# Windowed sums of streams one and two loaded, added on VectorE and stored; stream four's target rows gathered

## The chip, the cores and the metric

The kernel runs on one core of a Trainium2 chip. The metric is the device time of one execution in microseconds, the median of three runs. TensorE (PE) multiplies, VectorE (DVE) and ScalarE (ACT) work elementwise, GpSimd (POOL) here issues DMAs whose descriptors software writes, SyncE (SP) issues the others. Each engine works through its own instructions in order and waits on semaphores for the rest.

## The reference

A graph of 50,000 nodes with 128 features and 50,000 edges; the edges are sorted by `dst`. First three steps of message passing, then one attention layer over the same edges, both with a residual and a row normalisation:

```python
for _ in range(num_steps):                       # 3
    e = jnp.concatenate([h[src], h[dst]], axis=-1)
    e = jax.nn.relu(e @ Wm1 + bm1)
    e = e @ Wm2 + bm2
    m = jax.ops.segment_sum(e, dst, num_segments=n_nodes)
    h = jax.nn.relu(jnp.concatenate([h, m], axis=-1) @ Wn + bn)
...
score = K[src] * Q[dst] * (1.0 / np.sqrt(dh)) * Eh
s = jnp.exp(jnp.clip(jnp.sum(score, axis=-1), -5.0, 5.0))
wV = jax.ops.segment_sum(V[src] * s[:, :, None], dst, num_segments=N)
Z = jax.ops.segment_sum(s, dst, num_segments=N)
h_attn = (wV / (Z[:, :, None] + ATTN_EPS)).reshape(N, D)
h = batch_norm(x + h_attn, gamma1, beta1)
h = batch_norm(h + jax.nn.relu(h @ W1 + b1) @ W2 + b2, gamma2, beta2)
...
x = _layernorm(x + L0(x, ...)); x = _layernorm(x + L1(x, ...))
```

## The kernel before, in words

The program is a row of stages; a stage's tiles carry its letter. `start_sums` (a), three times `pass_messages` (m) with `update_nodes` (u) between, `finish_messages` (f, residual and row normalisation), `attend` (t), `finish_attention` (y), `feed_forward` (z), `finish_output` (o).

The edges are cut into four streams, each a quarter of the sorted list. A group is 128 consecutive edges of each stream, 512 edges in all, and there are 98 groups, two at a time in two sets of buffers (`b` is 0 or 1, `i` the pair, group n = 2i + b). Since `dst` is sorted, the targets of a group's 128 edges of a stream lie in a window of 1, 2, 2 or 3 chunks of 128 rows (`SPANS`), from a base row in the table `bases`. The program tests once whether all targets lie in their windows and whether windows cross, and takes the windowed form if so, else a general one.

Per group, in the windowed form of pass m: POOL gathers the 512 source rows by four indirect DMAs (`gather_rows_of`). SP reads four bases into registers and loads the four windows (8 chunks of 64 KB), and the list of offsets in a window, broadcast to all partitions. DVE compares offsets with row numbers (`find_target_rows`, `target_row`) and columns with offsets (`find_spread`, `spread`): 0/1 matrices that let PE pick target rows out of a window (`pick_targets`) and sum messages into a window (`sum_windows`). PE's step for group n is: first layer (n), transposes of the sources (n+1), picks for streams one and two (n+1), second layer (n), picks for three and four (n+1), window sums (n). ScalarE does half of the hidden layer and copies the sums from PSUM; DVE does the other half, adds the bias (`add_bias`, L1134), which the window sums wait for, and copies the picked targets. POOL adds the copied sums into the table in DRAM by four accumulating DMAs (`add_group`, L732), each group after the adds of the group before have landed.

Attention runs the same way with one more stage in flight: DVE's step for group n spreads, scores and weighs group n+1, copies the picked targets of n+2 and finds the target rows of n+3; PE's step projects n+1, turns and picks n+2, sums n. Its window sums go in three rounds over two PSUM banks. SP loads windows, edge rows and offsets of a group (`load`), in that order.

`finish_messages` and `finish_output` go by 49 blocks of 1024 rows: DVE adds the residual, takes row statistics, waits for ScalarE's root, inverts it and makes the shift; ScalarE then scales eight row pieces; POOL stores. `total` has two buffers.

The order of the work is that of the code; there is no planner.

## Time and profile before

| | us |
|---|---|
| median of three runs | 5338.3 (5337.8 to 5344.9) |
| profiled execution | 5338.3 |
| its span | 5335.5 |
| PE busy | 4548.2 (85%) |
| DMA q0 (POOL's), share of 16 engines | 43.3% |
| DMA q1 (SP's), share of 16 engines | 34.8% |
| DVE / ACT / POOL busy | 2939.0 / 1846.5 / 3161.2 |

The share of busy time is a mean over stages with different limits, so it says little here; the profile has to be read stage by stage. By the first and last matmul of each, pass m runs from 210 to 1122, from 1321 to 2232 and from 2432 to 3344 us, attention from 3618 to 4520. In the trace a float32 matmul is two instructions and a transpose is one; pitches (from start to start) are safer to read than durations, since pipelined matmuls overlap.

### The profile page before, as it was taken

What the parts mean: (1) busy time and instruction counts of PE and PEld (TensorE: products, weight loads), DVE (VectorE), ACT (ScalarE), POOL (GpSimd) and SP (SyncE); (2) the same over time, 40 slices, a digit from 0 to 9 for tenths busy, and PEclk for the clock granted to TensorE, in tenths of its full rate; (3) what the DMA queues carried; (4) which work ended last, traced back from release to release, by engine and by line L of the source; (5) the groups of instructions that cost most, each with busy time, mean ns of one, the idle gap of its engine ahead of it and who ended that gap; (6) DMA issues with size and microseconds to landing.
All of it is one profiled execution on the core that took longest, in us unless ns stands there. A gap on an engine that the chain in (4) does not pass through costs nothing. (4 is left out here: it accounts for less than half of the span.)

```text
span 5335.5 us, 118044 instructions
## 1 busy us (share of the span) xinstructions
PE 4548.2 (85%) x29424; PEld 3665.6 (69%) x29424; DVE 2939.0 (55%) x8276; ACT 1846.5 (35%) x3788; POOL 3161.2 (59%) x3430
## 2 busy tenths in 40 slices
PE   7799999987999999888999999008999998579933
PEld 7677777767777777686777777007888887544432
DVE  3354454533555555334455545675766675855577
ACT  2222222222222222232222222573444443333388
POOL 1488888832888888516888887116888887000001
PEclk9899999999999999999999999558999999989955
DMA  7799999977888888797888888577999998630357
GB/s 272 228 199 200 201 200 200 199 207 272 169 170 171 170 170 170 147 316 172 171 170 170 170 170 161 185 287 183 204 206 205 202 206 170 208 139 0 113 194 255
DMA packets 722814, 1013.90 MB, mean 190 GB/s; under 512 B 98361, under 2 KB 552470, under 8 KB 722742
## 3 DMA queue, kind: packets, MB, share of 16 engines
q0 software_dynamic: 315568, 455.80, 43.3%
q1 hardware_dynamic: 403798, 556.13, 34.8%
q10 hardware_dynamic: 3376, 1.12, 0.1%
q8 instruction: 31, 0.51, 0.0%
q14 instruction: 41, 0.34, 0.0%
HBM read 631.54 MB, written 381.12 MB: 190 GB/s over the span
## 5 line engine op out<-in xcount | busy, mean ns | idle before, releaser
L732 POOL DMA_DIRECT2D sums<-window_sums_m x1176 | 1082.6, 1410 | 154.1 <-issue 78.1
L664 POOL DMA_INDIRECT gathered_m<-sums,numbers_m x784 | 780.7, 996 | 261.4 <-issue 240.4
L1079 ACT COPY window_sums_m<-ps_sum_m 128x512 f32<-128x512 f32 x588 | 315.7, 589 | 1407.5 <-PE ps_sum_m L1020 1407.5
L1006 PE MATMUL ps_turn_m<-target_row_m,windows_m 128*128 128x128 f32 x4704 | 625.5, 276 | 0.0
L962 PE MATMUL ps_msg_m<-Wm2n_sb,hidden_m 128*128 128x128 f32 x4704 | 579.6, 276 | 2.7 <-issue 2.7
L1006 PEld LDWEIGHTS ps_turn_m<-target_row_m,windows_m 128*128 128x128 f32 x4704 | 576.6, 193 | 0.0
L1020 PE MATMUL ps_sum_m<-messages_m,spread_m 128*128 128x128 f32 x4704 | 573.6, 275 | 2.3 <-DVE messages_m L1134 2.3
L948 PE MATMUL ps_hidden_m<-turned_m,Wm_sb 128*128 128x512 f32 x1176 | 554.6, 594 | 0.0
L1134 DVE TENSOR_TENSOR messages_m<-ps_msg_m,bm2n_all 128x512 f32<-128x512 f32 x294 | 203.4, 692 | 635.4 <-PE ps_msg_m L962 635.4
L952 PE MATMUL ps_hidden_m<-turned_m,Wm_sb 128*128 128x512 f32 x1176 | 552.6, 592 | 0.0
L1020 PEld LDWEIGHTS ps_sum_m<-messages_m,spread_m 128*128 128x128 f32 x4704 | 548.9, 192 | 2.9 <-DVE messages_m L1134 2.9
L962 PEld LDWEIGHTS ps_msg_m<-Wm2n_sb,hidden_m 128*128 128x128 f32 x4704 | 547.2, 191 | 5.1 <-ACT hidden_m L1060 5.1
L1122 DVE TENSOR_SCALAR hidden_m<-ps_hidden_m,bm_col 128x512 f32<-128x512 f32 x294 | 221.1, 752 | 597.5 <-PE ps_hidden_m L952 597.5
L664 POOL DMA_INDIRECT gathered_t<-x_table,numbers_t x392 | 394.9, 1007 | 138.4 <-issue 117.7
L664 POOL DMA_INDIRECT gathered_m<-in_x_dram,numbers_m x392 | 390.7, 997 | 136.7 <-issue 124.0
L800 DVE TENSOR_SCALAR target_row_m<-offsets_m,window_row 128x128 f32<-128x128 f32 (+1 forms) x1764 | 440.5, 321 | 44.9 <-DMA offsets_m<-offset_table 44.9
L952 PEld LDWEIGHTS ps_hidden_m<-turned_m,Wm_sb 128*128 128x128 f32 x1176 | 223.4, 190 | 281.3 <-issue 281.3
L732 POOL DMA_DIRECT2D attn_sums<-window_sums_t x392 | 362.8, 1422 | 33.9 <-DMA attn_sums<-window_sums_t 18.9
L1060 ACT ACTIVATE hidden_m<-ps_hidden_m,bm_col 128x512 f32<-128x512 f32 x294 | 202.2, 688 | 432.3 <-PE ps_hidden_m L952 430.8
L811 DVE TENSOR_SCALAR spread_m<-window_col,offset_col 128x256 f32<-128x256 f32 (+2 forms) x1176 | 350.3, 372 | 0.0
L948 PEld LDWEIGHTS ps_hidden_m<-turned_m,Wm_sb 128*128 128x128 f32 x1176 | 201.8, 192 | 141.2 <-issue 141.2
L938 PEld LDWEIGHTS ps_turn_m<-ident,gathered_m 128*128 128x128 f32 x1176 | 147.4, 141 | 214.6 <-issue 153.6
(179 smaller groups left out, 7150.3 us busy)
## 6 DMA issues: line engine op xcount, KB each, us to landing
offsets_m<-offset_table SPq DMA_DIRECT2D x294, 256.0 KB
sums<-window_sums_m POOLq DMA_DIRECT2D x588, 128.0 KB
sums<-window_sums_m POOLq DMA_DIRECT2D x294, 192.0 KB
sums_in_u<-sums SPq DMA_DIRECT2D x98, 512.0 KB
sums<-new_sums_u POOLq DMA_DIRECT2D x98, 512.0 KB, 4.6
windows_m<-sums SPq DMA_DIRECT2D x392, 128.0 KB
windows_m<-sums SPq DMA_DIRECT2D x196, 192.0 KB
attn_sums<-zeros SPq DMA_DIRECT2D x99, 272.0 KB, 3.1
```

What stands on the lines that cost most here:

```text
L664: pool.indirect_dma_start(out=into, out_offset=None, in_=table, in_offset=bass.IndirectOffsetOnAxis(ap=index, axis=0)).then_inc(s["gathere ...
L732: pool.dma_start(window_of(table, bases[j], j), rows_in, accum_op=ALU.add).then_inc(s["scattered"][b][j], 16)
L800: last = dve.tensor_scalar(target_row[b][:, at:at + n * span, :].rearrange("p (n c) q -> p n c q", c=span)[:, :, c, :], offsets[b][:, some ...
L811: last = dve.tensor_scalar(spread[b][:, chunks_of(j), :].rearrange("p c q -> p (c q)"), g.window_col[:, chunks_of(j), :].rearrange("p c q ...
L948: pe.matmul(ps_hidden[m][:, :], g.Wm1_sb[:, 0, m * D:(m + 1) * D], turned[0][:, :], start=True, stop=False)
L952: pe.matmul(ps_hidden[m][:, :], g.Wm1_sb[:, 1, m * D:(m + 1) * D], turned[1][:, :], start=False, stop=True).then_inc(s["hidden_summed"][m], 1)
L962: mm = pe.matmul(ps_msg[:, j * D:(j + 1) * D], hidden[m][:, j * P:(j + 1) * P], g.Wm2n_sb[:, m, :], start=(m == 0), stop=(m == 1))
L1006: mm = pe.matmul(to, windows[b][:, FIRST[j] + c, :], target_row[b][:, FIRST[j] + c, :], start=(c == 0), stop=(c == SPANS[j] - 1))
L1020: mm = pe.matmul(ps_sum[u][:, (at + c) * D:(at + c + 1) * D], spread[b][:, FIRST[j] + c, :], messages[:, j, :], start=True, stop=True)
L1079: last = act.copy(window_sums[b][:, 4 * u:4 * u + 4, :].rearrange("p c f -> p (c f)"), ps_sum[u][:, :])
L1122: dve.tensor_scalar(hidden[1][:, :], ps_hidden[1][:, :], g.bm1_col[:, 1:2], 0.0, ALU.add, ALU.max).then_inc(s["hidden_ready"][1], 1)
L1134: dve.tensor_tensor(messages[:, :, :], ps_msg[:, :].rearrange("p (j c) -> p j c", c=D), g.bm2n_all[:, :].unsqueeze(1).broadcast_to([P, TIL ...
```

## The change

Streams one and two no longer use accumulating DMAs. SP loads the present sums of their windows (a band of 1 + 2 chunks) into `bands`, DVE adds PSUM and band, and ScalarE's DMA queue stores the result. SP may load a band only after the stores of the group before have landed. Streams three and four still go through POOL's accumulating DMAs. The target rows of stream four are gathered by a fifth indirect DMA and transposed, in place of a 3-chunk window, its comparison matrix and six matmul instructions. The offsets that are compared are 16-bit, so their load is half as large. In `finish_messages` the next block's residual is added before the shift is found, in `finish_output` half of it, and POOL takes three of the eight row pieces there. The test for crossing windows now spans groups. The diff, cut:

```diff
-PICKED = (0, 1, 2, 3)
+PICKED = (0, 1, 2)
 FETCHED = tuple(j for j in range(TILES) if j not in PICKED)
 GATHERS = TILES + len(FETCHED)
+PICK_CHUNKS = sum(SPANS[j] for j in PICKED)
+RETURNED = (0, 1)
+ACCUMULATED = tuple(j for j in range(TILES) if j not in RETURNED)
+RETURN_CHUNKS = sum(SPANS[j] for j in RETURNED)
+LAG = 4
...
+            dve.tensor_scalar(near_offsets[0:G, :], offsets[0:G, :], -1.0, float(WINDOW), ALU.max,
+                              ALU.min).then_inc(near_ready, 1)
...
     def add_group(i, b):
-        bases = [pool.value_load(g.bases[0:1, bass.ds(i * 2 * TILES + b * TILES + j, 1)], min_val=0,
-                                 max_val=g.N - WINDOW) for j in range(TILES)]
+        bases = {j: load_base(g, pool, i, b, j) for j in ACCUMULATED}
         pool.wait_ge(s["result_ready"][b], i + runs + 1)
 
-        wait_for_scatters(s, pool, 1 - b, i + runs + b)
+        wait_for_scatters(s, pool, 1 - b, i + runs + b, ACCUMULATED)
         gate(g, pool)
-        for j in range(TILES):
+        for j in ACCUMULATED:
...
+def load_bands(g, s, sp, runs, i, b, table, bands):
+
+
+    bases = {j: load_base(g, sp, i, b, j) for j in RETURNED}
+    wait_for_scatters(s, sp, 1 - b, i + runs + b, RETURNED)
+    gate(g, sp)
+    for j in RETURNED:
+        sp.dma_start(bands[b][:, chunks_of(j), :].rearrange("p c f -> p (c f)"), window_of(table, bases[j], j)
+                     ).then_inc(s["bands_loaded"][b], 16)
+
+
+def return_bands(g, s, act, runs, i, b, bases, window):
+
+
+    act.wait_ge(s["bands_added"][b], i + runs + 1)
+    gate(g, act)
+    for j in RETURNED:
+        table, rows_in = window(b, j)
+        act.dma_start(window_of(table, bases[j], j), rows_in).then_inc(s["scattered"][b][j], 16)
...
+                def step(i, b, with_bands):
+                    load_offsets(g, s, sp, runs, i, b, g.near_table, near_offsets, "target_rows_found")
+                    load_windows(g, s, sp, runs, i, b, table, windows)
+                    zero(i, b)
+                    if with_bands:
+                        load_bands(g, s, sp, runs, i - 1, b, g.sums[k % 2], bands)
...
-                if tiles[-1] == TILES - 1:
+                if 2 in tiles:
                     mm.then_inc(s["target_rows_picked"][b], 1)
...
+                pe.wait_ge(s["bands_added"][1 - b], i + runs + b)
+                for j in parts[0] + parts[1] + parts[2]:
                     u, at = place_of(j)
...
-                        pick_targets(*then, [0, 1])
+                        pick_targets(*then, [0, 1, 3])
                     second_layer(i, b)
                     if not last:
-                        pick_targets(*then, [2, 3])
+                        pick_targets(*then, [2])
                     sum_windows(i, b)
...
-                wait_for_scatters(s, act, b, i + runs)
+                bases = {j: load_base(g, act, i, b, j) for j in RETURNED}
+                wait_for_scatters(s, act, b, i + runs, ACCUMULATED)
                 act.wait_ge(s["combined"], (i + runs) * 2 + b + 1)
-                for u in range(2):
-                    last = act.copy(window_sums[b][:, 4 * u:4 * u + 4, :].rearrange("p c f -> p (c f)"),
-                                    ps_sum[u][:, :])
+                for j in ACCUMULATED:
+                    u, at = place_of(j)
+                    last = act.copy(window_sums[b][:, chunks_in_sums(j), :].rearrange("p c f -> p (c f)"),
+                                    ps_sum[u][:, at * D:(at + SPANS[j]) * D])
                 last.then_inc(s["result_ready"][b], 1)
+                return_bands(g, s, act, runs, i, b, bases, window_result_of)
...
+            def add_bands(i, b):
+                dve.wait_ge(s["bands_loaded"][b], (i + runs + 1) * 16 * len(RETURNED))
+                dve.wait_ge(s["combined"], (i + runs) * 2 + b + 1)
+                dve.tensor_tensor(window_sums[b][:, 0:RETURN_CHUNKS, :].rearrange("p c f -> p (c f)"),
+                                  ps_sum[0][:, 0:RETURN_CHUNKS * D],
+                                  bands[b][:, :, :].rearrange("p c f -> p (c f)"),
+                                  ALU.add).then_inc(s["bands_added"][b], 1)
...
+                    add_bands(i, b)
+                    if remain > 0:
                         find_spread(g, s, dve, runs, i + b, 1 - b, spread,
                                     lambda: dve.wait_ge(s["combined"], (i + runs) * 2 + b))
                     if remain > 1:
-                        find_target_rows(g, s, dve, runs, i + 1, b, offsets, target_row)
-
-                find_target_rows(g, s, dve, runs, 0, 0, offsets, target_row)
-                find_target_rows(g, s, dve, runs, 0, 1, offsets, target_row)
+                        find_target_rows(g, s, dve, runs, i + 1, b, near_offsets, target_row)
...
+            def measure_rows(n, i, b):
                 dve.wait_ge(s["residual_added"][b], i + 1)
 
                 dve.wait_ge(s["shifts_ready"], n)
                 row_statistics(g, dve, s, total[b], stats, row_moments, n)
+
+            def find_shifts(n, b):
                 dve.wait_ge(s["rooted"], n + 1)
-                dve.reciprocal(inverse[:, :, :], root[:, :, :]).then_inc(s["inverted"], 1)
+                dve.reciprocal(inverse[b][:, :, :], root[:, :, :]).then_inc(s["inverted"], 1)
                 dve.wait_ge(s["inverted"], n + 1)
-                dve.scalar_tensor_tensor(out=minus_mean[:, :, :], in0=row_moments[:, :, 0:1], scalar=-1.0,
-                                         in1=inverse[:, :, :], op0=ALU.mult,
+                dve.scalar_tensor_tensor(out=minus_mean[b][:, :, :], in0=row_moments[:, :, 0:1], scalar=-1.0,
+                                         in1=inverse[b][:, :, :], op0=ALU.mult,
                                          op1=ALU.mult).then_inc(s["shifts_ready"], 1)
 
-            over_early_blocks(g, dve, body)
+            def body(n, i, b, then):
+                measure_rows(n, i, b)
+                if then:
+                    add_residual(*then)
+                find_shifts(n, b)
...
-        rounds = ((3,), (0, 1), (2,))
+        rounds = (RETURNED, (3,), (2,))
...
+                def step(i, b, last=False):
+                    load(i, b, True, last)
+                    load_bands(g, s, sp, 0, i - 1, b, g.attn_sums, bands)
+
+                load(0, 0, True)
+                load(0, 1, True)
+                for i in loop(sp, 1, PAIRS - 1):
+                    step(i, 0)
+                    step(i, 1)
...
                     if r == 2:
-                        pe.wait_ge(s["part_copied"], 2 * n + 1)
+                        pe.wait_ge(s["bands_added"][b], i + 1)
...
 
-                wait_for_scatters(s, act, b, i)
-                for r in range(3):
+                bases = {j: load_base(g, act, i, b, j) for j in RETURNED}
+                wait_for_scatters(s, act, b, i, ACCUMULATED)
+                for r in (1, 2):
                     act.wait_ge(s["combined"][b], 3 * i + r + 1)
                     cols = sum(SPANS[j] for j in rounds[r])
-                    copied = s["part_copied"] if r < 2 else s["result_ready"][b]
-                    act.copy(window_sums[b][:, round_at[r]:round_at[r] + cols, :].rearrange("p c f -> p (c f)"),
-                             ps_sum[r % 2][:, 0:cols * AT]).then_inc(copied, 1)
+                    last = act.copy(window_sums[b][:, round_at[r]:round_at[r] + cols, :].rearrange("p c f -> p (c f)"),
+                                    ps_sum[r % 2][:, 0:cols * AT])
+                last.then_inc(s["result_ready"][b], 1)
+                return_bands(g, s, act, 0, i, b, bases, window_result_of)
...
                         copy_picked(*ahead(i, b, 2))
+                    add_bands(i, b)
                     if remain > 2:
-                        find_target_rows(g, s, dve, 0, *ahead(i, b, 3), offsets, target_row)
-
-                find_target_rows(g, s, dve, 0, 0, 0, offsets, target_row)
+                        find_target_rows(g, s, dve, 0, *ahead(i, b, 3), near_offsets, target_row)
...
-                for r in range(ROWS):
+                for r in range(ACT_ROWS):
...
+            def add_residual(n, i, b, h):
+                if h == 0:
+                    dve.wait_ge(s["z_turned"], n + 1)
+                    dve.wait_ge(s["x1_loaded"][b], i * 16 + 16)
+
+                    dve.wait_ge(s["normed"][b], i)
+                    dve.wait_ge(s["rest_normed"][b], i)
+                cols = slice(h * HALF, (h + 1) * HALF)
+                return dve.tensor_tensor(total[b][:, cols], ps_turn[h][:, :], x1_in[b][:, cols], ALU.add)
...
+            def body(n, i, b, then):
+                add_residual(n, i, b, 1).then_inc(s["residual_added"][b], 1)
+                dve.wait_ge(s["residual_added"][b], i + 1)
                 dve.wait_ge(s["shifts_ready"], n)
-
-                dve.wait_ge(s["normed"][b], i)
-                for h in range(2):
-                    cols = slice(h * HALF, (h + 1) * HALF)
-                    add = dve.tensor_tensor(total[b][:, cols], ps_turn[h][:, :], x1_in[b][:, cols], ALU.add)
-                add.then_inc(s["residual_added"][b], 1)
-                dve.wait_ge(s["residual_added"][b], i + 1)
                 row_statistics(g, dve, s, total[b], stats, row_moments, n)
+                if then:
+                    add_residual(*then, 0)
...
+                for r in range(ACT_ROWS, ROWS):
+                    row = slice(r * D, (r + 1) * D)
+                    last_row = pool.tensor_scalar(rows_out[b][:, row], total[b][:, row], inverse[b][:, r, :],
+                                                  minus_mean[b][:, r, :], ALU.mult, ALU.add)
+                last_row.then_inc(s["rest_normed"][b], 1)
```

On PE, the step of a group in pass m: `ps_hidden` is the first layer, `ps_msg` the second, `ps_turn` sources or targets, `ps_sum` the window sums (one row here is one matmul of the program). Before:

```order
L948 MATMUL ps_hidden_m<-turned_m,Wm_sb 128x512 x2
L952 MATMUL ps_hidden_m<-turned_m,Wm_sb 128x512 x2
L938 MATMUL ps_turn_m<-ident,gathered_m 128x128 x4
L1006 MATMUL ps_turn_m<-target_row_m,windows_m 128x128 x3
L962 MATMUL ps_msg_m<-Wm2n_sb,hidden_m 128x128 x8
L1006 MATMUL ps_turn_m<-target_row_m,windows_m 128x128 x5
L1020 MATMUL ps_sum_m<-messages_m,spread_m 128x128 x8
```

The same step now:

```order
L1014 MATMUL ps_hidden_m<-turned_m,Wm_sb 128x512 x2
L1018 MATMUL ps_hidden_m<-turned_m,Wm_sb 128x512 x2
L1004 MATMUL ps_turn_m<-ident,gathered_m 128x128 x4
L1072 MATMUL ps_turn_m<-target_row_m,windows_m 128x128 x3
L1069 MATMUL ps_turn_m<-ident,gathered_m 128x128
L1028 MATMUL ps_msg_m<-Wm2n_sb,hidden_m 128x128 x8
L1072 MATMUL ps_turn_m<-target_row_m,windows_m 128x128 x2
L1087 MATMUL ps_sum_m<-messages_m,spread_m 128x128 x8
```

Three matmuls of the program have gone from between second layer and window sums, and one transpose has come in ahead of the second layer.

On SP, in attention, from one load of a band to the next (register loads of the bases among them), now:

```order
L798 DMA bands_t<-attn_sums 128x136
L798 ISA
L798 DMA bands_t<-attn_sums 128x272
L751 TENSOR_LOAD bases
L751 ISA x2
L819 ISA
L819 DMA windows_t<-x_table 128x128
...
L819 DMA windows_t<-x_table 128x256
L1514 DMA edges_in_t<-in_edge_attr_dram 128x3x128
L1523 DMA edges_in_t<-in_edge_attr_dram 128x128
L827 DMA near_offsets_t<-near_table 128x512
```

The bands of group n stand behind the load of group n+2 and ahead of the whole load of group n+3, whose offsets come last.

On DVE, in attention, the end of one step and the next, now (`bands_t` is the added row):

```order
L1788 COPY targets_t_t<-ps_target_t 128x512
L1838 TENSOR_TENSOR window_sums_t<-ps_sum_t,bands_t 128x408
L853 TENSOR_SCALAR target_row_t<-near_offsets_t,window_row 128x128
L853 TENSOR_SCALAR target_row_t<-near_offsets_t,window_row 128x2x128 x2
L864 TENSOR_SCALAR spread_t<-window_col,offset_col 128x128
L864 TENSOR_SCALAR spread_t<-window_col,offset_col 128x256 x2
L864 TENSOR_SCALAR spread_t<-window_col,offset_col 128x384
L1797 TENSOR_TENSOR qk_t<-ps_query_t,keys_values_t 128x512
```

The add of group n's bands has come in between the copy of group n+2's targets and the target rows of group n+3, which read the offsets.

## Rows read from the trace of the kernel before

**Rows 1.** Stretches: busy PE, PEld, DVE, ACT, POOL; clock, DMA share, GB/s.
```profile
1400.00:2200.00 800.00, 800.00 (x5180) 629.51 (x5179) 406.24 (x1125) 212.40 (x435) 663.04 (x694) 1.00 0.84 170
...
3617.60:4519.70 902.10, 834.96 (x6271) 789.01 (x6272) 621.47 (x1666) 389.47 (x832) 744.23 (x770) 0.98 0.94 200
```
**Rows 2.** Timeline of PE in pass m: start, us, instruction, count.
```profile
1795.62 1.95 PE L1020 MATMUL ps_sum_m<-messages_m,spread_m 128*128 128x128 f32 x16
...
1799.13 1.88 PE L952 MATMUL ps_hidden_m<-turned_m,Wm_sb 128*128 128x512 f32 x4
...
1801.95 1.97 PE L962 MATMUL ps_msg_m<-Wm2n_sb,hidden_m 128*128 128x128 f32 x16
1803.76 1.28 PE L1006 MATMUL ps_turn_m<-target_row_m,windows_m 128*128 128x128 f32 x10
1804.87 1.95 PE L1020 MATMUL ps_sum_m<-messages_m,spread_m 128*128 128x128 f32 x16
```
**Rows 3.** Timeline of PE, last group of the first pass; idle before in brackets.
```profile
1114.51 1.88 PE L952 MATMUL ps_hidden_m<-turned_m,Wm_sb 128*128 128x512 f32 x4
1117.28 2.02 PE L962 MATMUL ps_msg_m<-Wm2n_sb,hidden_m 128*128 128x128 f32 x16 [0.89 <-issue]
1120.09 2.05 PE L1020 MATMUL ps_sum_m<-messages_m,spread_m 128*128 128x128 f32 x16 [0.78 <-DVE messages_m L1134]
```
**Rows 4.** Waits of POOL over the whole run: total us, times, longest.
```profile
POOL gathered_t L664 <- issue: 117.7, 360, 8.3
```
**Rows 5.** Timeline of SP's DMA issues in attention.
```profile
4103.86 4.03 SPq L766 DMA_DIRECT2D windows_t<-x_table  x4
4108.17 0.38 SPq L1414 DMA_DIRECT2D edges_in_t<-in_edge_attr_dram  x1
4108.74 0.34 SPq L1423 DMA_DIRECT2D edges_in_t<-in_edge_attr_dram  x1
4109.34 0.33 SPq L774 DMA_DIRECT2D offsets_t<-offset_table  x1
```
**Rows 6.** Timeline of DVE in attention.
```profile
4000.21 0.69 DVE L1677 TENSOR_TENSOR qk_t<-ps_query_t,keys_values_t 128x512 f32<-128x512 f32 x1
...
4003.97 0.68 DVE L1668 COPY targets_t_t<-ps_target_t 128x512 f32<-128x512 f32 x1
4005.55 1.48 DVE L800 TENSOR_SCALAR target_row_t<-offsets_t,window_row 128x128 f32<-128x128 f32 x6 [0.90 <-DMA offsets_t<-offset_table]
4007.46 1.14 DVE L811 TENSOR_SCALAR spread_t<-window_col,offset_col 128x128 f32<-128x128 f32 x4 [0.42 <-PE ps_sum_t L1526]
```
**Rows 7.** Groups by line and form: busy us, mean ns, idle before.
```profile
L732 POOL DMA_DIRECT2D attn_sums<-window_sums_t x392 | 362.8, 1422 | 33.9 <-DMA attn_sums<-window_sums_t 18.9 <-issue 9.0 <-ACT window_sums_t L1600 4.5
...
L1600 ACT COPY window_sums_t<-ps_sum_t 128x272 f32<-128x272 f32 x98 | 37.9, 386 | 19.0 <-PE ps_sum_t L1526 13.3 <-issue 0.6
```
**Rows 8.** DMA issues by line: count, KB each, median us from issue to landing.
```profile
attn_sums<-zeros SPq DMA_DIRECT2D x99, 272.0 KB, 3.1
...
offsets_t<-offset_table SPq DMA_DIRECT2D x98, 256.0 KB, 4.7
...
edges_in_t<-in_edge_attr_dram SPq DMA_DIRECT2D x98, 192.0 KB, 2.8
...
sums<-zeros SPq DMA_DIRECT2D x2, 256.0 KB, 2.2
```
**Rows 9.** Timeline of finish_messages, first block's shift.
```profile
3367.22 0.17 DVE L1289 SCALAR_TENSOR_TENSOR minus_mean_f<-moments_f,inverse_f 128x8 f32<-128x8 f32 x1
3367.30 1.22 DVE L1279 SCALAR_TENSOR_TENSOR total_f<-sums_in_f,kept 128x1024 f32<-128x1024 f32 x1
3367.42 3.18 ACT L1310 ACTIVATE kept<-total_f,minus_mean_f,inverse_f 128x128 f32<-128x128 f32 x8 [0.47 <-DVE minus_mean_f L1289]
```
**Rows 10.** Timeline of DVE, last block's shift of finish_messages.
```profile
3596.13 0.17 DVE L1289 SCALAR_TENSOR_TENSOR minus_mean_f<-moments_f,inverse_f 128x8 f32<-128x8 f32 x1
```
**Rows 11.** Waits of DVE in finish_output, 5084 to 5250 us: total, times, longest.
```profile
DVE inverse_o L2122 <- ACT root_o L2067: 12.5, 34, 0.4
```

More of the change, by code:

```diff
@@ L683, in scatter_in_turn, with wait_for_scatters @@
     scatter_tile(g, s, pool, b, j, scatter)
-def wait_for_scatters(s, eng, b, groups):
-    for j in range(TILES):
+def wait_for_scatters(s, eng, b, groups, streams=range(TILES)):
+    for j in streams:
         eng.wait_ge(s["scattered"][b][j], 16 * groups)
@@ L1272, in _, with add_residual @@
         def _(dve):
-            def body(n, i, b, last, kept):
+            def add_residual(n, i, b, last, kept):
                 dve.wait_ge(s["sums_loaded"][b], i * 16 + 16)
@@ L2130, in _ @@
+            for i in loop(dve, 0, g.BLOCKS // 2):
+                body(i * 2, i, 0, (i * 2 + 1, i, 1))
+                body(i * 2 + 1, i, 1, (i * 2 + 2, i + 1, 0))
+            body(g.BLOCKS - 1, g.BLOCKS // 2, 0, None)
         @block.gpsimd
```

211 lines of the change are left out of this document (134 added, 77 removed).

## The prediction

> **What bounds the kernel now.** I read the busy time by stretch first, since the shares over the whole span mix stages [rows 1]. In pass m PE is busy for all of its 800 us: PE's row of instructions is the bound. From window sums to window sums it is 1804.87 - 1795.62 = 9.25 us per group [rows 2], and 98 groups of three passes make half of the time. In attention PE is busy for 835 of 902 us (9.2 us per group) and the DMA engines at 0.94; POOL has 744 us busy and 118 us of short gaps between its gathers, so 862 of 902, and is the nearest to full [rows 1, 4]. Attention is therefore bound by POOL's queue of gathers and adds, with PE close behind.
>
> The second view is the timeline of PE, and in it the last group of a pass, which has no picks for a next group: there PE stands still for 0.78 us ahead of the window sums and waits for DVE's bias [rows 3]. The third is SP's and DVE's timelines in attention: SP takes 5.5 us from its first window to the offsets [rows 5], and DVE waits 0.9 us for just those offsets already [rows 6].
>
> **The change part by part, against the profiled execution of 5338.3 us (the median is the same).**
>
> *Pass m, PE.* Removed are the six matmul instructions that pick stream four; added is one transpose. Ten pick instructions take 1804.87 - 1803.76 = 1.11 us [rows 2], so six are 0.67 us and a transpose about 0.11: on PE's row 0.56 us less per group, 164 us in 294 groups. But the six stand between the second layer and the window sums, and there they cover DVE's bias. The last group shows what is left without cover: from second layer to window sums 1120.09 - 1117.28 = 2.81 us [rows 3], against 1804.87 - 1801.95 = 2.92 with all ten [rows 2]. So 0.11 us is gained, not 0.67. The transpose goes ahead of the second layer. There the last group needs 1117.28 - 1114.51 = 2.77 us for the hidden layer [rows 3] and the steady one takes 1801.95 - 1799.13 = 2.82 [rows 2]: no slack, so its 0.11 us counts in full. A PE that starts again after a wait takes 0.1 us longer over the sixteen (2.05 against 1.95 us), some of which the next instructions feel. Sum: between 0 and +0.1 us per group, I take +0.05: 294 x 0.05 = +15 us. Bounds -0.1 and +0.15: -30 and +45 us.
>
> *Pass m, bands.* The chain is DVE's add, the store, its landing, SP's load, its landing, the next add. ScalarE first copies five chunks (two copies, about 0.9 us), then issues two DMAs (0.6, the pitch of two issues in rows 5), the store lands after 3.1 us, the nearest row being the 272 KB write; SP issues two loads (0.7) that land after 2.8 us, as the 192 KB load of rows 8: 8.1 us, against 9.3 for a group. SP comes to the band in time, as three windows, the offsets and the register loads take it under 6 us. It is hidden, by 1.2 us; with the slower landing of 4.7 us [rows 8] for both it would be 11.6 us, a rival below. DVE's own add is about 0.6 us, in the time in which it waits for the first layer anyway, and it makes three comparisons fewer.
>
> *Attention.* Here the order matters. DVE adds the bands of group n and then at once wants the offsets of group n+3 for its target rows. SP loads those last in its load of n+3, which stands behind the bands of n. And SP may load the bands of n only when the store of n-1 has landed. So the offsets cannot be early. I follow the loop from the add of group n (time A):
>
> add of 408 columns, from 0.69 us for 512: 0.57; PE's third round, four instructions at 0.11 us [rows 2] and 0.2 to reach ScalarE: 0.65; ScalarE's copy 0.39 [rows 7]; gate and two issues 0.67; store lands 3.1 [rows 8]; SP's two issues for the bands of n+1: 0.67; then SP loads group n+4: three windows at (4.03 - 0.33) / 3 = 1.23, so 3.7, then 0.6 to the edges and 1.2 to the offsets [rows 5]: 5.5; the offsets land 2.8 after that, as a 192 KB load (half of the bytes of the load that took 4.7) [rows 8]; three comparisons, 640 of the 1024 columns of 1.48 us: 0.9; spread of n+3 1.2; score to copied targets 4004.65 - 4000.21 = 4.4 [rows 6]; then DVE adds the bands of n+2.
>
> Sum 20.9 us for two groups, 10.4 for one, against 9.2: 98 x 1.2 = +118 us. Bounds: both landings at 2.2 us [rows 8] give 19.4, 9.7 per group, +49; both at 4.7 give 24.4, 12.2 per group, +294. I keep the middle rows, which are transfers of the same size class on the same queue. What the change takes off POOL and PE (rival B) is real but no longer on the path; the stall takes the place of POOL as the bound. PE will be busy some 75% there; at 93% its clock is 0.98 of full [rows 1], and what it may lose more I leave to the bounds.
>
> The Trainium skill (DMA: Bandwidth & Descriptors, "Anatomy of one DMA") puts a DMA at about 2.0 us plus its bytes by 436 GB/s. By it, as an estimate, the store would land after 2.5 and the offsets after 2.3 us, the loop would be 19.8 us, attention +69, and the whole 5419. The trace is above the rule: 2.8 us for 192 KB where it says 2.4.
>
> *finish_messages.* Before, a block takes (3596.13 - 3367.22) / 48 = 4.77 us [rows 9, 10], all on DVE, with 0.45 us of it a wait for the root. Now the residual of block n+1 is added before the shift of n, to fill that wait. But `total` has two buffers: the add must wait until ScalarE has scaled block n-1, which starts 0.2 to 0.3 us after the shift of n-1 and takes 3.18 us. Then the add 1.22, and 0.3 for the reciprocal and the next shift: 0.25 + 3.18 + 0.05 + 1.22 + 0.3 = 5.0 us. 48 x 0.23 = +11 us. Bounds -10 (only the root's wait goes, in the part that DMA does not bind) and +20.
>
> *finish_output.* Here ScalarE scales five pieces only, so the add finds its buffer free; the wait for the root, 12.5 us in 34 blocks or 0.37 per block [rows 11], is covered: 48 x 0.37 = -18 us. POOL's three pieces are not in the trace; anything under 1 us each is hidden before the half add needs them. Bounds -25 and 0 (the last third of the blocks is near the DMA limit).
>
> *Setup* gets some eight small dependent DVE instructions at 0.2 us: +2 us.
>
> Sum: +15 + 118 + 11 - 18 + 2 = +128: about **5466 us**.
>
> **Rivals.**
>
> *A. PE's shorter row counts.* If DVE's bias were ready earlier than the last group shows, pass m would fall to 9.25 - 0.56 = 8.69: -164 + 118 - 5 = 5287 us. For it: PE's 800 of 800 us. Against it: the 0.78 us wait of rows 3, seen at the end of each pass. 6%.
>
> *B. Attention gets faster.* If the offsets were early after all (landings near 2 us, SP issuing faster than in rows 5), POOL would be what counts: an add is 362.8 / 392 = 0.93 us [rows 7], a gather (744 - 363 + 118) / 392 = 1.27 [rows 1, 4, 7], so one gather more and two adds less are 0.6 us less per group, 8.6 in place of 9.2. That is -59, with +15 - 5: about 5289 us. For it: POOL is the bound now and gets lighter. Against it: the SP order. 9%.
>
> *C. The bands bind in pass m as well.* If store and load land at 3.6 us each under the adds of POOL, the loop is 9.4 us, and at 4 us 10.2: between +0.15 and +0.9 us per group, say +0.4 in the mean: +118 on top, about 5580. It decides from 3.7 us per landing on. For it: the 4.7 of rows 8, for a load queued behind others. Against it: stores have a queue to themselves. 10%.
>
> *D. The stall in attention is small* (9.4 per group): with pass m at 0, the whole is 5338 + 20 - 5, within or just over 0.2%. 8%.
>
> *E. The general form is taken*, if the new test across groups fails: its scatters wait for each other four times a group, many milliseconds more. The targets are sorted and the streams a quarter of the list apart. 1%.
>
> **How the numbers follow.** My forecast 66%, A 6, B 9, C 10, D 8, E 1. A measurement here can tell 0.2% (about 11 us). Faster by more: A, B, 1 of D: 16%. Within: 6% (most of D). Slower: 78%. The likeliest case by itself goes from 5385 (attention at its lower bound) to 5570; to hold 8 in 10 I go from 5340 to 5580, which leaves out A and B, E and the upper half of C.
>
> **What would show it.** Pass m: the window sums wait for the bias about 0.6 us in each group and the pass keeps its 911 us within 20. Attention: over 950 us; DVE's target rows wait several us per group for the offsets, SP waits for the store's landing ahead of the bands, POOL waits for numbers or results. finish_messages: the add waits for ScalarE's scaling, 5.0 us per block. finish_output: ScalarE no longer the busiest, 4.4 to 4.5 us per block. Wrong, if attention is at or under 902 us, or if pass m falls by more than 30 us or grows by more than 45.

## The result, and the profile after

The changed kernel takes 5448.6 us (median of 4, 5445.1 to 5453.0) against 5341.4 (4 runs of before beside it, 5337.8 to 5344.9): ratio 1.0201, 95% interval [1.0183, 1.0219]. It is slower by 107 us; forecast were 5466 us and a range of 5340 to 5580.

The profiled execution has a span of 5449.2 us. By stage (from the first to the last matmul; in the finishing stages from the first to the last row shift), in us:

| stage | before | after | change | forecast |
|---|---|---|---|---|
| pass m, three passes | 911.7, 910.7, 911.6 | 915.0, 913.3, 912.6 | +6.9 | +15 |
| attention | 902.1 | 1032.1 | +130.0 | +118 |
| finish_messages | 228.9 | 241.3 | +12.4 | +11 |
| finish_output | 233.7 | 205.9 | -27.8 | -18 |
| start of the first pass m | 210.2 | 218.4 | +8.2 | +2 |

The last row is mostly scatter: with the same code up to there, nine later kernels began pass m between 213.2 and 220.8 us, and one with the setup of before at 215.0. The rest of the 113.7 us between the two profiled spans, -16 us, lies in the stages and gaps that the table leaves out.

First the stretches that answer to those of [rows 1] (width; busy PE, PEld, DVE, ACT, POOL; clock, DMA share, GB/s):

```profile
1400.00:2200.00 800.00, 771.05 (x4737) 584.54 (x4736) 408.03 (x954) 193.04 (x433) 589.93 (x605) 1.00 0.73 163
3636.10:4668.20 1032.10, 820.50 (x5781) 760.03 (x5782) 600.40 (x1470) 332.44 (x734) 666.67 (x680) 0.95 0.75 171
```

In pass m PE is no longer busy all the time, and yet the passes are no shorter. In attention each of the five engines shown has less to do than before, and the DMA engines stand at 0.75 in place of 0.94: it is stopped by waiting, not by work.

The waits in attention (engine, what waits, for what: us in total, times, longest), of DVE, SP, PE and POOL:

```profile
DVE target_row_t L853 <- DMA near_offsets_t<-near_table: 379.4, 96, 20.2
...
DVE window_sums_t L1838 <- DMA bands_t<-attn_sums: 8.3, 2, 8.1
...
SPq L99 <- DMA attn_sums<-window_sums_t: 231.0, 97, 6.8
...
PE ps_sum_t L1644 <- DVE window_sums_t L1838: 196.1, 98, 4.9
...
POOL attn_sums L765 <- ACT window_sums_t L1718: 178.3, 86, 8.3
```

DVE waits 3.9 us in each group for the offsets, and hardly ever for the bands themselves. SP waits 2.4 us in each group for the store of the group before. The timelines of SP and of DVE (start, us; idle before in brackets) show how these two belong together:

```profile
4135.00 0.85 SPq L798 DMA_DIRECT2D bands_t<-attn_sums  x2
4136.92 2.70 SPq L819 DMA_DIRECT2D windows_t<-x_table  x3
4139.90 0.38 SPq L1514 DMA_DIRECT2D edges_in_t<-in_edge_attr_dram  x1
4140.48 0.33 SPq L1523 DMA_DIRECT2D edges_in_t<-in_edge_attr_dram  x1
4141.07 0.33 SPq L827 DMA_DIRECT2D near_offsets_t<-near_table  x1
```

```profile
4128.94 0.57 DVE L1838 TENSOR_TENSOR window_sums_t<-ps_sum_t,bands_t 128x408 f32<-128x408 f32 x1
...
4144.17 0.91 DVE L853 TENSOR_SCALAR target_row_t<-near_offsets_t,window_row 128x128 f32<-128x128 int16 x3 [3.12 <-DMA near_offsets_t<-near_table]
...
4150.67 0.57 DVE L1838 TENSOR_TENSOR window_sums_t<-ps_sum_t,bands_t 128x408 f32<-128x408 f32 x1
```

```profile
4130.55 0.85 ACTq L809 DMA_DIRECT2D attn_sums<-window_sums_t  x2
```

This is the forecast's loop (the last fence is ScalarE's store of group n). From the add of group n (4128.94) to SP's bands of n+1 it is 6.06 us, on to the offsets of n+4 6.07, on to the comparison 3.10, on to the add of n+2 6.50. The loop shown takes 21.7; the mean over the stage is 2 x 1032.1 / 98 = 21.1. The loop shown is a slow one in its first piece: read off the same timelines for each of the groups 6 to 89, the pieces are 5.16, 6.24, 3.40 and 6.09 us in the mean, 20.9 in all. The landings in it (count, KB each, median us from issue to landing):

```profile
attn_sums<-window_sums_t ACTq DMA_DIRECT2D x98, 136.0 KB, 2.7
...
near_offsets_t<-near_table SPq DMA_DIRECT2D x98, 128.0 KB, 3.3
```

Pass m on PE, to be read beside [rows 2, 3]:

```profile
1793.71 1.95 PE L1028 MATMUL ps_msg_m<-Wm2n_sb,hidden_m 128*128 128x128 f32 x16
1795.50 0.61 PE L1072 MATMUL ps_turn_m<-target_row_m,windows_m 128*128 128x128 f32 x4
1796.44 2.05 PE L1087 MATMUL ps_sum_m<-messages_m,spread_m 128*128 128x128 f32 x16 [0.34 <-DVE messages_m L1204]
...
1805.72 2.05 PE L1087 MATMUL ps_sum_m<-messages_m,spread_m 128*128 128x128 f32 x16 [0.34 <-DVE messages_m L1204]
```

Where the picks went, an idle 0.34 us is left ahead of the window sums, and a group takes 1805.72 - 1796.44 = 9.28 us, against 9.25.

finish_messages, DVE and ScalarE:

```profile
3455.34 1.23 DVE L1359 SCALAR_TENSOR_TENSOR total_f<-sums_in_f,kept 128x1024 f32<-128x1024 f32 x1 [0.79 <-ACT kept L1408]
```

```profile
3451.94 3.19 ACT L1408 ACTIVATE kept<-total_f,minus_mean_f,inverse_f 128x128 f32 x8 [1.69 <-DVE minus_mean_f L1373]
```

The early add waits 0.79 us here until ScalarE has scaled the eight pieces of the block before last, as the forecast had it; it does so in 47 of the 49 blocks, 42 us in all.

### The profile page after: what moved, and what is told of

Its sections match the earlier page's. It is cut to its first block and busy times, and to the rows that moved or that the text cites. A ratio compares the mean times of both kernels' runs of the same rounds, so it can differ in the third digit from the quotient of the medians.

```text
span 5449.2 us, 118208 instructions
## 1 busy us (share of the span) xinstructions
PE 4447.2 (82%) x27462; PEld 3493.3 (64%) x27462; DVE 2918.6 (54%) x7498; ACT 1666.9 (31%) x3544; POOL 2896.8 (53%) x3185
## 5 line engine op out<-in xcount | busy, mean ns | idle before, releaser
L693 POOL DMA_INDIRECT gathered_m<-sums,numbers_m x980 | 957.3, 977 | 488.9 <-issue 269.6
L765 POOL DMA_DIRECT2D sums<-window_sums_m x588 | 572.2, 1180 | 57.7 <-ACT window_sums_m L1148 44.2
L1072 PE MATMUL ps_turn_m<-target_row_m,windows_m 128*128 128x128 f32 x2940 | 427.5, 277 | 1.0 <-DVE target_row_m L853 0.4
L1211 DVE TENSOR_TENSOR window_sums_m<-ps_sum_m,bands_m 128x384 f32<-128x384 f32 x294 | 163.8, 557 | 484.9 <-PE ps_sum_m L1087 462.3
L1148 ACT COPY window_sums_m<-ps_sum_m 128x256 f32<-128x256 f32 x588 | 221.6, 429 | 645.9 <-PE ps_sum_m L1087 645.9
L1018 PEld LDWEIGHTS ps_hidden_m<-turned_m,Wm_sb 128*128 128x128 f32 x1176 | 223.5, 190 | 281.5 <-issue 281.5
L1644 PE MATMUL ps_sum_t<-messages_t,spread_t 128*128 128x136 f32 x1568 | 232.3, 292 | 196.6 <-DVE window_sums_t L1838 196.1
L1072 PEld LDWEIGHTS ps_turn_m<-target_row_m,windows_m 128*128 128x128 f32 x2940 | 378.0, 193 | 2.2 <-issue 2.2
L1644 PEld LDWEIGHTS ps_sum_t<-messages_t,spread_t 128*128 128x128 f32 x1568 | 201.4, 195 | 216.7 <-DVE window_sums_t L1838 215.9
L1192 DVE TENSOR_SCALAR hidden_m<-ps_hidden_m,bm_col 128x512 f32<-128x512 f32 x294 | 220.7, 751 | 213.3 <-PE ps_hidden_m L1018 213.2
L853 DVE TENSOR_SCALAR target_row_m<-near_offsets_m,window_row 128x256 f32<-128x256 int16 (+1 forms) x882 | 288.4, 380 | 43.0 <-DMA near_offsets_m<-near_table 43.0
```

Source lines behind the costliest of these rows:

```text
L693: pool.indirect_dma_start(out=into, out_offset=None, in_=table, in_offset=bass.IndirectOffsetOnAxis(ap=index, axis=0)).then_inc(s["gathere ...
L765: pool.dma_start(window_of(table, bases[j], j), rows_in, accum_op=ALU.add).then_inc(s["scattered"][b][j], 16)
L853: last = dve.tensor_scalar(target_row[b][:, at:at + n * span, :].rearrange("p (n c) q -> p n c q", c=span)[:, :, c, :], offsets[b][:, some ...
L1018: pe.matmul(ps_hidden[m][:, :], g.Wm1_sb[:, 1, m * D:(m + 1) * D], turned[1][:, :], start=False, stop=True).then_inc(s["hidden_summed"][m], 1)
L1072: mm = pe.matmul(to, windows[b][:, FIRST[j] + c, :], target_row[b][:, FIRST[j] + c, :], start=(c == 0), stop=(c == SPANS[j] - 1))
L1148: last = act.copy(window_sums[b][:, chunks_in_sums(j), :].rearrange("p c f -> p (c f)"), ps_sum[u][:, at * D:(at + SPANS[j]) * D])
```

## The experiments

My theory at this point: in attention the loss comes from the order on SP (offsets behind bands, bands behind the landing of a store); in pass m PE lost cover for DVE's bias; finish_messages lost by the early add; finish_output gained by the covered wait for the root. The rival for attention: the round trip of the bands by itself.

**Offsets ahead of the bands.** Three stages are edited, each read for itself:

```diff
 def step(i, b, last=False):            # SP in attention
-    load(i, b, True, last)             # windows, edges, offsets of this group
+    load(i, b, True, last)             # windows, edges
+    next_offsets(i, b)                 # offsets of the next group
     load_bands(g, s, sp, 0, i - 1, b, g.attn_sums, bands)
 # finish_messages: rows 0 to 4 on ScalarE, rows 5 to 7 on POOL
 # finish_output: both halves added after the shift again; split of 5 and 3 kept
```

> The changed kernel with three edits in three stages that do not touch each other, each read by its own stage. (1) Attention: SP loads the offsets of a group one step earlier, ahead of the bands that they stood behind. Theory 'order' (the loss is that offsets of group n+3 stand behind the bands of n on SP): DVE's wait for offsets goes, 378 us of waits to under 60; the loop that is left is one group long (add 0.57, third round 0.65, copy 0.39, issues 0.67, landing 2.7, SP's bands 0.7, landing 2.7: 8.3 us), POOL is the bound again at 8.6 to 8.9 us per group: attention 845 to 875 us against 1032. Rival 'round trip' (store, landing, load, landing is long by itself, whoever stands behind it): attention stays at 1000 to 1040 us, and DVE waits for the bands in place of the offsets. (2) finish_messages: POOL scales three of the eight pieces, so that total is free sooner. If the early add waits for ScalarE's scaling: 4.3 to 4.4 us per block, 205 to 212 us against 241; if something else makes the block longer: 235 to 245. (3) finish_output with the split between ScalarE and POOL kept, and the add in its old place after the shift: if covering the wait for the root is what paid, the stage goes back to 225 to 234 us; if the split is what paid, it stays at 206 to 218.

Attention took 972.7 us, between the two expectations:

```profile
3603.70:4576.40 972.70, 801.14 (x5781) 745.41 (x5782) 611.58 (x1463) 334.86 (x734) 682.33 (x679) 0.97 0.78 181
```

DVE's wait for offsets is gone (3.4 us in all), and the stage is 59 us shorter. In its place stand DVE's wait for the bands themselves, which was the sign of the rival, and waits of PE for the bands' add and for edges; edges also stand behind the bands on SP (the same kernel; PE from 3650 us on):

```profile
DVE window_sums_t L1856 <- DMA bands_t<-attn_sums: 96.3, 81, 8.1
...
PE ps_sum_t L1662 <- DVE window_sums_t L1856: 140.7, 94, 3.9
PE ps_turn_t L1582 <- DMA edges_in_t<-in_edge_attr_dram: 24.4, 35, 2.9
```

So neither theory alone was right. finish_messages fell to 203.9 us with the shared scaling, just under the 205 to 212 of the theory. finish_output went back to 235.9 (before the change: 233.7): the split by itself gains nothing.

**Three parts undone.**

```diff
 # pass m, PE
-pick_targets(*then, [0, 1, 3])
+pick_targets(*then, [0, 1])
 second_layer(i, b)
-pick_targets(*then, [2])
+pick_targets(*then, [3, 2])            # 3: the transpose of the gathered rows
 # finish_messages: add_residual after find_shifts again
 # finish_output: ACT_ROWS = ROWS, the early half add kept
```

> The changed kernel with three other edits, one in each of three stages. (1) finish_messages in its old order, the rest kept: theory (the early add waits for ScalarE to scale the block before last): 229 us as before the change, against 241; rival (something else of the change, as the two buffers of the inverse): 238 to 243. (2) finish_output with the early half add kept and all eight pieces on ScalarE: if the split pays, 228 to 240 us as before the change; if the early half add pays, under 216. (3) Pass m: the transpose of stream four's gathered rows is moved behind the second layer, where it stands beside DVE's bias: theory 'cover' (PE waits there anyway, and ahead of the second layer it does not): 0.10 us per group less, passes at 903 to 906 us against 912 to 915; rival (neither place has room, or both have): 911 to 915. Attention is untouched: 1028 to 1036.

Pass m took 904.8, 903.1 and 903.4 us: 0.10 us per group less, as the theory 'cover' said. finish_messages: 226.7, just under the 229 of the theory. Attention, which this run leaves alone, took 1031.8 us again. finish_output: 226.0, between the two expectations, so the early half add by itself gives 8 us of the 28. Each of its two parts leaves the other's bound standing (width; busy by engine; first the split alone, then the half add alone):

```profile
5144.30:5380.20 235.90, 91.18 (x376) 73.68 (x376) 189.42 (x961) 160.57 (x335) 89.95 (x192) 0.50 0.71 242
```

```profile
5201.90:5427.90 226.00, 91.22 (x376) 73.69 (x376) 184.22 (x959) 212.73 (x479) 24.97 (x47) 0.50 0.73 251
```

With the split alone, ScalarE falls from 216 to 161 us, but DVE's chain of add, statistics, root and shift still takes 4.8 to 5.0 us per block. With the half add alone, DVE's chain is shorter, but ScalarE is busy for 213 of 226 us, and DVE's add now waits for it.

**Gather alone.** The kernel before with one line changed (and its buffers fitted):

```diff
-PICKED = (0, 1, 2, 3)
+PICKED = (0, 1, 2)
```

> The kernel before, with stream four's target rows gathered by POOL in place of picked by PE, no bands, finishing stages as before. Its transpose stands behind the second layer. Pass m: theory 'cover' (DVE's bias is what ends between second layer and window sums): 9.15 to 9.25 us per group, passes at 900 to 910 us against 911; rival 'PE row count' (0.56 us less of PE per group comes out): 852 to 860. Attention: POOL was within 40 us of full there and gets 98 gathers of 1.27 us: 960 to 990 us against 902; if POOL was not the bound: 902 or less.

The passes took 996.7, 993.2 and 991.2 us, where I had expected 900 to 910: a miss. The second pass, and attention:

```profile
1417.60:2410.80 993.20, 903.62 (x5390) 673.47 (x5390) 384.82 (x973) 249.32 (x488) 835.49 (x872) 0.98 0.74 140
3892.50:4888.90 996.40, 815.59 (x5781) 766.57 (x5782) 575.56 (x1372) 390.20 (x832) 834.72 (x872) 0.95 0.86 169
```

POOL is busy 835 us in both, and waits another 141 us in short gaps between its gathers: 976 of 993 us in the second pass:

```profile
POOL gathered_m L665 <- issue: 140.9, 462, 0.5
```

I had read POOL as full in attention only. Both stages are set by five gathers and four adds, some 10.1 us. So in pass m the fifth gather is affordable only because the bands take two adds off POOL. For attention the forecast's numbers hold: POOL's 862 us of [rows 1, 4] and 98 gathers of 1.27 give 986, and 996 came, just over the 960 to 990 expected.

**Bands alone.** All streams picked again, the rest as in the changed kernel.

```diff
-PICKED = (0, 1, 2)
+PICKED = (0, 1, 2, 3)
```

(In pass m the order is that of before again, streams one and two ahead of the second layer, three and four behind it.)

> The changed kernel with all four streams picked by PE again: bands and finishing stages as in the changed kernel. Pass m: theory (bands hidden under the group's time): 909 to 914 us; rival (the bands take part in the 9.3 us): under 900 or over 920. Attention: theory 'order': the loop of two groups gets one window load more on SP ahead of the offsets (1.2 us) and three more columns of comparisons (0.5): 22.8 in place of 21.1, 11.4 us per group, 1100 to 1135 us; rival 'round trip' (independent of what SP and DVE do between): 1020 to 1040; rival 'gather' (the loss in attention comes from the fifth gather): 900 to 920.

Attention took 1160.2 us, more than the 1100 to 1135 of the theory, far from both rivals. DVE's wait for offsets is the longest of all, as in the changed kernel:

```profile
DVE target_row_t L853 <- DMA near_offsets_t<-near_table: 404.5, 82, 21.7
```

With the longer stall the granted clock fell too, to 0.89 in the mean:

```profile
3678.00:4838.20 1160.20, 931.00 (x6271) 866.71 (x6272) 658.10 (x1764) 340.41 (x734) 577.43 (x579) 0.89 0.71 163
```

The 6271 matmul instructions that took 835 us of PE at 0.98 before [rows 1] took 931 here. The second and third pass took 911.6 and 911.8, as expected; the first, where SP also stores zeros, 946.0, in the range of the rival, with DVE waiting for bands:

```profile
DVE window_sums_m L1211 <- DMA bands_m<-sums: 163.3, 81, 3.5
```

There the bands' loop of rival C binds. Whether by slower landings or by what SP issues ahead of the bands, no run separates.

**Bands from rows that nothing writes.** The test of the wait by itself:

```diff
 def load_bands(...):
-    wait_for_scatters(s, sp, 1 - b, i + runs + b, RETURNED)
+    sp.wait_ge(s["bands_added"][b], i + runs)          # the buffer alone
-    ... window_of(table, bases[j], j)
+    ... window_of(table, g.SPARE_ROWS, j)
 def return_bands(...):                                  # ScalarE, ahead of its store
+    wait_for_scatters(s, act, 1 - b, i + runs + b, RETURNED)
 def add_bands(i, b):                                    # DVE, ahead of its add
+    wait_for_scatters(s, dve, b, i, RETURNED)
```

> The changed kernel with one edit in attention: SP loads the bands from rows that nothing writes in this stage, so that the load waits for its buffer alone and not for the store of the group before (the sums of streams one and two are therefore not accumulated; ScalarE's store waits for the landing of the one before, 9 us earlier, and all instructions and bytes are as they were, in SP's old order, with the offsets behind the bands). Theory 'wait' (the whole loss is that SP stands at the store's landing, with the offsets behind it): both loops are open, POOL's queue is the bound again, 8.65 to 9.0 us per group, attention 850 to 885 us against 1032 (and 973 with the offsets ahead). Rival 'work' (two more loads on SP, two stores and an add are too much for these queues as they are): 960 to 1040.

```profile
3642.50:4482.40 839.90, 773.56 (x5781) 725.31 (x5782) 607.50 (x1470) 333.06 (x734) 669.57 (x680) 0.99 0.88 210
```

Attention took 839.9 us, 8.57 per group, just under the theory's 850 and 62 less than before the change: with the same DMAs and bytes, in the same order, the whole loss goes with SP's wait for the store's landing. The bands are read from the same few rows each time here, so a cheaper load is not excluded, but DVE shows no wait for a band. The 8.57 us is also the 8.6 that rival B gave for an attention bound by POOL. POOL works for 669.6 us here and has these gaps besides, 799 of 840 us in all:

```profile
POOL gathered_t L693 <- issue: 129.0, 422, 0.6
```

**Bands' streams summed second.** With the offsets ahead as above, PE's third round no longer waits for the bands:

```diff
-rounds = (RETURNED, (3,), (2,))
+rounds = ((3,), RETURNED, (2,))
```

> Attention with the offsets ahead, and the streams of the bands summed second in place of first (stream four first, as before the change), so that PE's third round waits for ScalarE's copy and not for the bands. If it was PE's third round, behind the bands' add, that passed the round trip on to PE, ScalarE and POOL, what is left is the round trip by itself: add 0.6, to ScalarE and two issues 1.1, landing 2.9, SP's wait and two issues 1.2, landing 3.3: 9.1 to 9.4 us per group, attention 890 to 925 us against 973. If the round trip is not what binds with the offsets ahead, but POOL's queue of gathers with its wait for ScalarE: 850 to 880; if none of it: 965 to 975. Pass m has the transpose behind the second layer: 903 to 905; finish_messages is shared between ScalarE and POOL: 203 to 206; finish_output as in the changed kernel: 204 to 208.

Attention took 969.0 us, a miss: the edges were still behind the bands on SP, and PE waited for them, 340 us, of which 247 before the first group:

```profile
PE ps_turn_t L1582 <- DMA edges_in_t<-in_edge_attr_dram: 340.2, 55, 246.9
```

**Everything ahead of the bands.** One step more between SP's loads and its bands:

```diff
-    load_bands(g, s, sp, 0, i - 1, b, g.attn_sums, bands)          # two groups back
+    load_bands(g, s, sp, 0, i - 2 + b, 1 - b, g.attn_sums, bands)  # three groups back
```

> The changed kernel with one number of SP's order in attention changed: the bands of a group stand behind the loads of three groups on in place of two, so that windows, edges and offsets of the group that is wanted next are all issued before SP waits for the store's landing. Theory 'order' in the form that the last runs left (whatever stands behind the bands on SP is late: with the offsets alone moved, the edges were the next): no wait of DVE for offsets or of PE for edges, and what is left is the round trip with PE's third round behind the add, 9.2 to 9.7 us per group: attention 905 to 955 us, against 1032 and 973. If the round trip with its third round is what bound at 973: 960 to 975. If SP's order does not matter: 1020 to 1040.

Attention took 985.7 us, a miss, outside all three ranges. Offsets and edges are on time in the steady loop, but it is no better than the offsets alone. PE's third round waits for the add in all 98 groups:

```profile
PE ps_sum_t L1647 <- DVE window_sums_t L1841: 167.6, 98, 4.9
```

I read this as the round trip with the third round in it; the next run takes the two apart.

**The same, with the bands' streams summed second**, and with pass m and finish_messages as in the runs above:

```diff
-load_bands(g, s, sp, 0, i - 1, b, g.attn_sums, bands)
+load_bands(g, s, sp, 0, i - 2 + b, 1 - b, g.attn_sums, bands)
-rounds = (RETURNED, (3,), (2,))
+rounds = ((3,), RETURNED, (2,))
```

> As bands_later in attention, with the bands' streams summed second, so that PE's third round does not wait for them (that alone gave nothing, 969 against 973, while the edges stood behind the bands). Theory: the two-group loop over SP and the third round are both gone; left is add 0.6, two issues 0.9 behind ScalarE's copy, landing 2.8, two issues on SP 0.9, landing 3.1 and some 0.3 for signals, 8.6 to 9.0 us, beside POOL's 8.6: attention 845 to 885 us. If the round trip is longer than that: up to 930. The rest as in parts_kept (pass m 903 to 905 us, finish_messages 203 to 206, finish_output 204 to 208), whose attention took 889: the whole 5220 to 5260 us, ratio 0.975 to 0.982; over 5267 if the round trip binds.

Attention took 910.1 us. What is left is DVE's wait for the bands' landing:

```profile
DVE window_sums_t L1855 <- DMA bands_t<-attn_sums: 134.6, 89, 3.8
```

910.1 / 98 = 9.29 us is above the 8.6 to 9.0 that I had worked out and inside the second case. It is the round trip: over the groups 6 to 93 it is 0.84 us in the mean from the add to ScalarE's store, 0.87 for its two issues, 3.77 on to SP's load of the next band and 3.74 on to the next add, 9.22 in all. The last two pieces hold the landings, but also what SP and DVE take until they get to the next instruction; no row parts the two. The whole took 5279.0 us (4 runs), ratio 0.9867 [0.9850, 0.9883].

**The parts that pay, together.** Pass m with the transpose behind the second layer, finish_messages shared, finish_output as changed, and for attention the form of before, with 16-bit offsets:

```diff
 # in attention alone:
-PICKED, RETURNED = (0, 1, 2), (0, 1)
+PICKED, RETURNED = (0, 1, 2, 3), ()
-rounds = (RETURNED, (3,), (2,))
+rounds = ((3,), (0, 1), (2,))
```

> The parts that the runs showed to pay, together: pass m of the changed kernel with the transpose behind the second layer, finish_messages shared between ScalarE and POOL, finish_output of the changed kernel, and attention as before the change (all streams picked, no bands; only its offsets come as 16-bit numbers, half the bytes). From the stages: 3 x 7.5 in pass m, 25 in finish_messages, 28 in finish_output less than before, attention 895 to 905, setup +2: 5258 to 5275 us, ratio 0.984 to 0.988. Rival (stages that I take as independent take from each other): over 5290.

5266.7 us against 5356.5 of before beside it: ratio 0.9841 [0.9824, 0.9857]. Attention, whose only edit is the 16-bit offsets, took 889.2: below my 895, and 13 us less than in the one profile of before, which was taken beside other runs. DVE's wait for offsets is 64.9 us there, against 106.1 before.

And with two edits more:

```diff
 # SP in attention: next_offsets(i, b) in place of the group's own
 # pass m, PE
-pick_targets(*then, [0, 1])
+pick_targets(*then, [0])
 second_layer(i, b)
-pick_targets(*then, [3, 2])
+pick_targets(*then, [1, 3, 2])
```

> As parts_kept, with the offsets of attention loaded one step earlier on SP, and in pass m the picks of stream two moved behind the second layer as well. If DVE's wait for offsets in the attention of before (0.9 us per group) sets the pace: attention 860 to 885; if POOL's queue does, as I read it: 895 to 903. In pass m the stretch ahead of the second layer has a floor of 2.77 us against 2.82, and the stretch behind it 2.81: 0.00 to 0.05 us per group less, 898 to 904 us per pass; if the picks behind it are no longer covered, up to 0.3 more: 930. In all 5235 to 5275 us.

5260.4 us, ratio 0.9822 [0.9806, 0.9838], the best of all and not to be told from parts_kept. Attention is again 889.2, between the two expectations, though DVE's wait for offsets is down to 4.1 us. So that wait does not set the pace, and what the smaller offsets changed stays open. Pass m took 903.4, 903.9 and 904.4: its stretch ahead of the second layer is at its floor.

```profile
1320.80:2224.70 903.90, 879.69 (x5389) 670.90 (x5390) 449.05 (x1068) 218.27 (x488) 668.73 (x678) 1.00 0.74 162
3579.30:4468.50 889.20, 832.14 (x6271) 784.66 (x6272) 619.73 (x1656) 387.71 (x832) 746.98 (x770) 0.99 0.93 189
3356.50:3559.80 203.30, 0.00 (x0) 0.00 (x0) 177.31 (x912) 111.73 (x288) 89.58 (x192) 0.50 0.83 294
5043.20:5247.90 204.70, 91.39 (x376) 73.69 (x376) 182.02 (x960) 160.66 (x335) 89.94 (x192) 0.50 0.80 277
```

## Why the prediction was right

*Attention: right, in mechanism and size.* The forecast's loop of two groups was 20.9 us and is 21.1. By its pieces, forecast and mean of the groups 6 to 89: from the add to SP's bands 5.4 and 5.16; to the offsets 6.2 and 6.24; to the comparison 2.8 and 3.40; to the next add 6.5 and 6.09. The store landed sooner than its row (2.7 against 3.1), the offsets later (3.3 against 2.8). These errors cancel: that the sum came out to 0.2 us is in part luck.

The Trainium skill (DMA: Bandwidth & Descriptors, "Anatomy of one DMA") gives its fit for DMAs that GpSimd issues; carried over to ScalarE's and SP's queues, as an estimate, it gave 2.5 and 2.3 us for these two landings and so +69 us. For the store, at 2.7 us, it was nearer than the row, for the offsets, at 3.3, further off; the two together took 6.0 us, where it gave 4.8 and the rows 5.9.

The experiments add what the forecast could not tell: there are three loops over the same wait. Open the wait, and attention takes 840 us. The round trip of store and load is 910; with PE's third round behind the add 973 to 986; with the offsets behind it 1032. The offsets were thus the last 46 to 59 us of the loss, and moving them alone does not repair it. Rival B was right that POOL gets lighter, and wrong that one would see it.

*Pass m: right in sign, half the size.* No gain from 0.56 us less of PE's row, since DVE's bias ends the stretch: from second layer to window sums it is 1796.44 - 1793.71 = 2.73 us, where I took 2.81 from the last group of a pass; so +0.03 and not +0.05 us per group. The transpose ahead of the second layer costs its 0.10 us in full, as its move showed. The wait ahead of the window sums is 0.34 us, not 0.6. One thing was missing: POOL in pass m was nearly as full as PE, and gather alone costs 82 us per pass there. In the second pass of the kernel before, 911 us long, POOL was busy for 741 us and had these gaps besides, 878 us in all:

```profile
POOL gathered_m L664 <- issue: 110.1, 360, 0.6
POOL sums L732 <- issue: 26.6, 59, 0.8
```

The change did not meet it, because its two parts come together. The bands are hidden, but for 23 us of waits in the first pass.

*finish_messages: right.* 5.06 us per block in the first part against the forecast's 5.0; undone, the stage falls back to 226.7.

*finish_output: right in sign, too small.* I priced only the wait for the root. The early half add also takes away the add's wait behind the shift, which stood beside [rows 11] in the same stretch before and which I put at nothing:

```profile
DVE total_o L2117 <- DVE minus_mean_o L2124: 10.3, 34, 0.4
```

With it the two waits are 22.8 us in 34 blocks, 0.67 per block, and in the first two thirds of the blocks a block became 0.7 us shorter: 4.74 and 4.95 us in turn before, 3.96 and 4.34 now. DVE's chain and ScalarE (216 of 234 us) stood so close together before that the split alone showed nothing and the half add alone 8 us.

*The sum.* Part of the nearness of the whole is luck. By the table, attention came out 12 us slower than forecast, pass m and finish_output together 18 us faster, and the -16 us outside the stages were in no term. Three figures of the prediction do not follow from its own terms: with +69 us the whole is 5417 and not 5419, and attention at its two bounds gives 5397 and 5642, not 5385 and 5570. None of them enters the 5466.

## What to carry to other kernels

A load that waits for the landing of a store holds up whatever stands behind it in its queue: put ahead of it everything that is wanted sooner, and then work out the round trip by itself, since that is the next bound. Where two engines are equally near to full, a change that relieves one shows little or nothing; look for the pair before you price a part, and try both together. And instructions that an engine runs while it would otherwise wait for another buy nothing when they go: the wait takes their place.

## What the runs showed of the hardware

Landings did not go by size: 136 KB stored in 2.7 us, 68 KB in 2.8, 128 KB loaded in 3.3, against 2.8 for 192 KB before [rows 8]. A bands' store and load in turn, 204 KB each way, came down to 9.29 us per group at best in these runs, beside the other traffic. And a stall can cost PE more than its length: the granted clock in attention was 0.99 where SP waited for no store, 0.95 in the changed kernel and 0.89 with bands alone. Both levels, 2.4 and 1.2 GHz, are in these means. How long PE stood still in all does not order them: with everything ahead of the bands it was busy for 814 of 986 us at 0.94, in the changed kernel for 821 of 1032 us at 0.95.
